# Vision tower block on one core: q's residual by stacked transposes, a block diagonal wp, packed qkv weights, half 0's output and routing under half 1's softmax

**Profile.** The page is one execution under the profiler, slowest core; times in us unless marked ns, Lnnn a source line. Parts: engine busy times, 40 slices in busy tenths (PEclk is TensorE's granted clock), DMA queues, the critical chain, the costliest instruction groups (busy, mean ns, idle before and its releaser), DMA issues.

```text
span 147.9 us, 2551 instructions
## 1 busy us (share of the span) xinstructions
PE 138.1 (93%) x941; PEld 119.8 (81%) x941; DVE 82.5 (56%) x196; ACT 69.0 (47%) x138; POOL 75.2 (51%) x71
## 2 busy tenths in 40 slices
PE   6998889998999998999969999999999999999990
PEld 2698779957885654758648999999999999999890
DVE  1057996787767596645699345537371726421132
ACT  0346651350751065144287694758585765441100
POOL 3062202264372779437179519787877878442000
PEclk9999999999999999855799999999999999999999
DMA  5999990000500050000000131748775615010005
GB/s 165 352 425 408 273 258 20 0 0 2 164 0 0 0 160 7 0 0 2 0 0 0 25 139 29 205 141 238 236 244 168 214 26 196 17 37 25 25 10 155
DMA packets 7336, 16.14 MB, mean 109 GB/s; under 512 B 1020, under 2 KB 3612, under 8 KB 7324
## 3 DMA queue, kind: packets, MB, share of 16 engines
q1 hardware_dynamic: 7324, 15.98, 34.4%
HBM read 14.09 MB, written 0.60 MB: 99 GB/s over the span
## 4 chain that ended last, share of the span: by engine, by line
PE 76%; DVE 13%; issue 3%; POOL 2%; SPq 2%; DMA 1%; ACT 1%
PE ps L376 46%; PE ps L478 27%; DVE x_part_lo L1062 2%; SPq L353 2%; DVE wqkv_lo L1068 2%; DMA y_all<-y 1%; DVE stats L909 1%; DVE w L971 1%; DVE acol L963 1%; POOL w L1182 1%; POOL rstd L1170 1%; PE ps L565 1%; DVE xn L918 1%; DVE h L931 1%; PE ps L411 1%
## 5 line engine op out<-in xcount | busy, mean ns | idle before, releaser
L1194 POOL TENSOR_TENSOR wexp<-raw,wexp 128x768 fp32r<-128x768 f32 (+1 forms) x15 | 38.8, 2588 | 19.3 <-ACT wexp L796 9.7
L478 PE MATMUL ps<-wexp,h_hi 128*120 128x384 f32 x96 | 27.5, 354 | 0.0
L376 PE MATMUL ps<-ei_hi,wexp 128*128 128x240 f32 x96 | 24.3, 278 | 0.3 <-issue 0.3
L478 PE MATMUL ps<-wexp,h_lo 128*120 128x192 f32 x96 | 24.1, 251 | 0.0
L376 PEld LDWEIGHTS ps<-ei_hi,wexp 128*128 128x128 f32 x96 | 18.1, 189 | 0.5 <-issue 0.5
L478 PEld LDWEIGHTS ps<-wexp,h_lo 128*120 128x120 f32 x96 | 17.7, 184 | 0.0
L1054 DVE SCALAR_TENSOR_TENSOR h_lo<-ps,h_hi 128x480 fp32r<-128x480 f32 x24 | 14.7, 653 | 5.3 <-ACT h_hi L809 5.1
L478 PEld LDWEIGHTS ps<-wexp,h_hi 128*120 128x120 f32 x96 | 17.4, 181 | 0.0
L1081 DVE TENSOR_TENSOR y<-ps,y_low 120x384 f32<-120x384 f32 x8 | 4.5, 558 | 22.8 <-ACT y_low L834 22.8
L376 PE MATMUL ps<-filler 128*128 128x512 bf16 x45 | 15.5, 480 | 1.5 <-DVE filler L1083 1.5
L809 ACT ACTIVATE h_hi<-ps 128x480 fp32r<-128x480 f32 x24 | 12.9, 563 | 6.1 <-PE ps L376 6.1
(11 more groups left out here) (131 smaller groups left out, 333.9 us busy)
## 6 DMA issues: line engine op xcount, KB each, us to landing
raw<-wexp_dram SPq DMA_DIRECT2D x8, 576.0 KB, 4.7
raw<-wexp_dram SPq DMA_DIRECT2D x8, 384.0 KB, 3.7
x<-x_dram SPq DMA_DIRECT2D x3, 588.0 KB, 7.0
raw_b<-wexp_b_dram SPq DMA_DIRECT2D x8, 192.0 KB, 4.0
y_all<-y SPq DMA_DIRECT2D x28, 45.0 KB, 2.8
wqkv<-wqkv_dram SPq DMA_DIRECT2D x1, 960.0 KB, 8.8
x<-x_dram SPq DMA_DIRECT2D x2, 294.0 KB, 3.9
out_dram<-res SPq DMA_DIRECT2D x4, 147.0 KB
```

What stands on the lines that cost most here:

```text
L376: return nc.tensor.matmul(o, a, b, start=first, stop=last)
L478: return nc.tensor.matmul(o, a, b, start=first, stop=last, skip_group_check=True)
L1194: nc.gpsimd.tensor_tensor(w[e % 2][:, 1, a:b], raw[:, e % 2, a:b], w[e % 2][:, 0, a:b].bitcast(F32), ALU.subtract).then_inc(done, 1)
```

**Old kernel.**

| what | value |
| --- | --- |
| time, median of 3 runs | 150.14 us (148.24 to 150.5) |
| the profiled execution: time, span | 149.67 us, 147.9 us |
| busy, share of span: TensorE | 138.1 us, 93% |
| VectorE, GpSimd, ScalarE | 82.5 us 56%, 75.2 us 51%, 69.0 us 47% |
| weights read for q, k and v | one transfer of 960.0 KB |
| span from the first expert product to the end | 80.9 us to 147.9 us |

**Task.**

```python
h = patches @ W_lin.T + b_lin                              # 784 x 192
xn = layernorm(h)
q, k, v = heads(xn @ Wqkv.T)                               # 12 heads of 16
alpha = softmax(sum_c(q * w_q) * SCALE, over the 49 tokens)
global_q = sum_n(alpha * q)
beta = softmax(sum_c(global_q * k * w_k) * SCALE, over the tokens)
global_k = sum_n(beta * k)
h = h + (global_k * v) @ Wp.T + bp + q                     # q is added back
x2 = layernorm(h)
probs = softmax(x2 @ w_router)                             # 8 experts
gate, idx = top_k(probs, 2)                                # 30 slots per group and expert
expert_in = dispatch(x2); y = relu(expert_in @ wi) @ wo    # 192 -> 768 -> 192
h = h + combine(y, gate)
```

**Patch.** The weights of q and k for their last 64 features lie side by side, so that one product of 128 output rows gives both; v keeps its own of 64. The zero padding is gone, and the array has 576 columns instead of 960. ScalarE copies a projection out of PSUM with three instructions instead of one, and the last 64 features are laid out by pairs of groups. q's residual is placed by transposes, three for each pair of groups, and the last 64 rows of wp stand twice in a block diagonal matrix of 384 columns, used once for each pair. Half 0's output stands ahead of v of half 1 on TensorE, its norms and routing move between the steps of half 1's softmax, and the bias additions, splits and fills move with them. The routing products read zeros on 64 more partitions.

```diff
-QKV_J = DA + DB + DB + DB
-QKV_W = 3 * QKV_J
+QKV_A = {"q": 0, "k": 2 * DA, "v": 3 * DA}
+QKV_B = {"q": (DA, 2 * DB), "v": (4 * DA, DB)}
+QKV_SPLIT = (slice(0, 2 * DA), slice(2 * DA, 3 * DA), slice(3 * DA, 4 * DA + DB))
+QKV_W = 4 * DA + DB
+B_ROWS = {"q": 0, "k": DB, "v": 0}
...
 _place("wp_a", D)
-_place("wp_b", D)
+_place("wp_b", 2 * D)
 _place("router_a", E)
...
         xn2t_a = sb("xn2t_a", [128, G, S])
-        xn2t_b = sb("xn2t_b", [DB, G, S])
+        xn2t_b = sb("xn2t_b", [128, G, S])
...
         comb7_zero = sem("comb7_zero")
+        xn2t_zero = sem("xn2t_zero")
         comb7_ready = sem("comb7_ready")
...
                     pe.wait_ge(proj_held["q"], half + 1)
-                n = "qkv".index(j)
                 if half == 0:
-                    pe.wait_ge(qkv_lo, 1 if j == "q" else 3)
-                w0 = QKV_J * n
-                t0 = TH * half
-                def product(o, at, tokens, first, last):
-                    hi, lo = (t[:, :, w0 + at:w0 + at + 128] for t in (wqkv_hi, wqkv_lo))
+                    pe.wait_ge(qkv_lo, 1 + "qkv".index(j))
+                tokens = slice(TH * half, TH * half + A_COLS)
+                def product(o, at, width):
+                    hi, lo = (t[:, :, at:at + width] for t in (wqkv_hi, wqkv_lo))
                     x_a, x_b = [t[:, tokens] for t in xnt_a], xnt_b[:, tokens]
-                    mm3(o, (hi[:, 0, :], lo[:, 0, :]), x_a, first, False)
+                    mm3(o, (hi[:, 0, :], lo[:, 0, :]), x_a, True, False)
                     mm(o, hi[:, 1, :], x_b, False, False)
-                    return mm(o, lo[:, 1, :], x_b, False, last)
-                product(a_blocks(bank), 0, slice(t0, t0 + A_COLS), True, True)
-                o = ps[:, bank + 1, 0:B_COLS]
-                product(o, DA + DB, slice(t0, t0 + B_COLS), True, False)
-                product(o, DA, slice(t0 + B_COLS, t0 + A_COLS), False, True).then_inc(proj_ready[j], 1)
+                    return mm(o, lo[:, 1, :], x_b, False, True)
+                last = product(ps[:, bank, 0:A_COLS], QKV_A[j], DA)
+                if j == "v":
+                    pe.wait_ge(proj_held["k"], half + 1)
+                if j in QKV_B:
+                    at, width = QKV_B[j]
+                    last = product(ps[0:width, bank + 1, 0:A_COLS], at, width)
+                last.then_inc(proj_ready[j], 1)
...
-            def out_operands(t, g):
+            def of_pair(t, b):
                 t = t[:].rearrange("p s n -> p (s n)")
-                r, c = DB * (g // 2), A_COLS + g % 2 * S
-                return t[:, g * S:g * S + S], t[r:r + DB, c:c + S], r
+                a = [t[:, g * S:g * S + S] for g in (2 * b, 2 * b + 1)]
+                return a, t[:, A_COLS + b * S:A_COLS + b * S + S]
...
-                bank = OUT_BANK[half]
-                pe.wait_ge(proj_held["v"], half + 1)
-                for g in range(GH):
-                    q_a, q_b, r = out_operands(att[half]["q"], g)
-                    o = ps[0:S, bank + g // 2, g % 2 * D:g % 2 * D + D]
-                    acc(o[:, 0:DA], q_a, const("ident"), g % 2 == 0, False)
-                    acc(o[:, DA:D], q_b, const("ident")[r:r + DB, r:r + DB], False, False)
+                pe.wait_ge(proj_held["q"], half + 1)
+                if half == 0:
+                    pe.wait_ge(att_shift[1], 1)
+                else:
+                    pe.wait_ge(proj_held["v"], 2)
+                def place(o, part, first=False):
+                    nc.tensor.matmul(o, part, const("ident"), start=first, stop=False, is_transpose=True,
+                                     skip_group_check=True)
+                for b in range(2):
+                    o = ps[0:S, OUT_BANK[half] + b, 0:2 * D].rearrange("p (g d) -> p g d", g=2)
+                    q_a, q_b = of_pair(att[half]["q"], b)
+                    for i in range(2):
+                        place(o[:, i, 0:DA], q_a[i], i == 0)
+                    place(o[:, :, DA:D], q_b)
...
-                bank = OUT_BANK[half]
                 pe.wait_ge(u_ready, half + 1)
-                for g in range(GH):
-                    o = ps[0:S, bank + g // 2, g % 2 * D:g % 2 * D + D]
-                    u_a, u_b, r = out_operands(att[half]["w"], g)
-                    acc(o, u_a, const("wp_a"), False, False)
-                    last = acc(o, u_b, const("wp_b")[r:r + DB, :], False, g % 2 == 1)
-                    if g % 2 == 1:
-                        last.then_inc(attn_out, 1)
+                for b in range(2):
+                    o = ps[0:S, OUT_BANK[half] + b, 0:2 * D]
+                    u_a, u_b = of_pair(att[half]["w"], b)
+                    for i in range(2):
+                        acc(o[:, i * D:i * D + D], u_a[i], const("wp_a"), False, False)
+                    acc(o, u_b, const("wp_b"), False, True).then_inc(attn_out, 1)
...
                     mm(o, xn2t_a[:, gg, :], const("router_a"), True, False)
-                    last = mm(o, xn2t_b[:, gg, :], const("router_b", DB), False, True)
+                    last = mm(o, xn2t_b[:, gg, :], const("router_b"), False, True)
                 last.then_inc(router_ready, 1)
...
             logits(0, 1)
+            pe.wait_ge(tables_loaded, 16)
+            residual_q(0)
+            attention_out(0)
             project("v", 1)
-            residual_q(0)
-            pe.wait_ge(tables_loaded, 16)
-            attention_out(0)
+            pe.wait_ge(proj_held["k"], 2)
+            fill(2)
             logits(1, 1)
-            residual_q(1)
-            pe.wait_ge(att_shift[1], 2)
-            fill(3)
-            pe.wait_ge(att_exp[1], 2)
-            fill(5)
             turn2(0)
             turn2(1)
-            fill(2)
-            attention_out(1)
+            pe.wait_ge(proj_held["v"], 2)
+            fill(5, 0)
+            residual_q(1)
+            pe.wait_ge(att_shift[1], 2)
             turn2(2)
             turn2(3)
+            fill(3)
+            pe.wait_ge(xn2t_zero, 1)
             router(0)
             router(1)
-            fill(4)
+            fill(3)
+            attention_out(1)
+            fill(8)
             turn2(4)
             turn2(5)
+            fill(2)
             turn2(6)
...
                 bank = PROJ_BANK[j][half]
+                b_bank = PROJ_BANK["q" if j == "k" else j][half] + 1
                 act.wait_ge(proj_ready[j], half + 1)
-                nc.scalar.activation(quads(att[half][j][:]), blocks(bank), ACT.Copy).then_inc(proj_held[j], 1)
+                if (j, half) == ("k", 0):
+                    act.wait_ge(qkv_lo, 3)
+                held = att[half][j][:].rearrange("p s n -> p (s n)")
+                nc.scalar.activation(held[:, 0:A_COLS], ps[:, bank, 0:A_COLS], ACT.Copy)
+                r = B_ROWS[j]
+                for i in range(2):
+                    src = ps[r:r + DB, b_bank, 0:A_COLS].rearrange("p (b i s) -> p b i s", b=2, i=2)[:, :, i, :]
+                    dst = held[DB * i:DB * i + DB, A_COLS:].rearrange("p (b s) -> p b s", b=2)
+                    last = nc.scalar.activation(dst, src, ACT.Copy)
+                last.then_inc(proj_held[j], 1)
...
             def split_qkv(j):
-                cols = slice(QKV_J * j, QKV_J * j + QKV_J)
+                cols = QKV_SPLIT[j]
                 nc.scalar.activation(wqkv_hi[:, :, cols], wqkv[:, :, cols], ACT.Copy).then_inc(qkv_hi, 1)
             def turned2(g):
-                copy_turned(g, tr2_ready, xn2t_a[:, g, :], xn2t_b[:, g, :], TURN_BANK + g % 2, xn2t_ready, g + 1)
+                copy_turned(g, tr2_ready, xn2t_a[:, g, :], xn2t_b[0:DB, g, :], TURN_BANK + g % 2, xn2t_ready, g + 1)
...
             hold("v", 1)
-            split_in(1)
-            att_exps(1, 1)
             norm_apply(4)
...
             turned2(1)
+            att_exps(1, 1)
+            norm_apply(5)
             split_x(0)
-            norm_apply(5)
-            split_x(1)
             turned2(2)
             turned2(3)
+            split_x(1)
+            route_exps(0)
+            split_in(1)
             turned2(4)
             turned2(5)
-            route_exps(0)
             turned2(6)
...
             def split_qkv(j):
-                cols = slice(QKV_J * j, QKV_J * j + QKV_J)
+                cols = QKV_SPLIT[j]
                 dve.wait_ge(qkv_hi, j + 1)
...
             nc.vector.memset(filler[:], 1.0).then_inc(filler_ready, 1)
+            nc.vector.memset(xn2t_b[DB:128], 0.0).then_inc(xn2t_zero, 1)
             dve.wait_ge(small_loaded, 16)
...
             softmax_shift(0, 1)
+            norm_stats(4)
             softmax_sum(0, 1)
             softmax_mean(0, 1)
-            norm_stats(4)
+            norm_stats(5)
             softmax_shift(1, 1)
-            norm_stats(5)
-            softmax_sum(1, 1)
-            softmax_mean(1, 1)
             dve.wait_ge(tables_loaded, 16)
             nc.vector.tensor_copy(tri[:], const("tri", S)).then_inc(cast_ready, 1)
+            softmax_sum(1, 1)
```

(59 more changed lines are left out.)

**Effect.** Change in run time: -3.6%.

The changed kernel takes 145.19 us (median of 4 runs, 142.89 to 147.26) against 149.62 us before; the ratio is 0.9635, with a 95% interval of 0.9555 to 0.9715, which is about 5.4 us less; the medians themselves lie 4.4 us apart. Some executions of either kernel show a lower granted clock and take longer, and the ratios compare only the runs without that, so a ratio need not be the quotient of two medians. Its profiled execution took 144.79 us with a span of 143.0 us, 4.9 us less than before.

The account below looks back on a forecast made before the run. Before the experts, TensorE's list and the softmax chain were taken to alternate as the bound; the experts are bounded by TensorE. 2.2 + 0.7 + 1.5 - 0.3 + 2.6 = 6.7 us off 150.14 us gave 143.4 us, range 140.8 to 146.8 us.

Parts of the forecast that it names:

- The middle term: Before half 1's second logits: with half 0's output ahead of v and residual by transposes, they start at 46.7 us, saving 2.2 us.
- Half 1's output: TensorE's attention output of half 1, now six products for eight, was to save about 0.7 us.
- The start: Half 0's k waits for the second weight split, with half the work: 1.5 us saved, 0.3 us given back by three copies.
- The routing: Half 0's routing done earlier, with fills around it: 2.6 us saved, part from the clock, part from VectorE's shorter list.
- The losing case: Early norms, transposes and router delay half 1's softmax and output some 3 us, low clock stays: about 151 us; slower, chance 0.03.

**Why the prediction was right on the time and wrong on the cause.**

The main cause of the 5.4 us is that the changed products on TensorE no longer alternate between operands of 128 and of 64 rows. The kernel before, with only its attention outputs and router products made 128 rows deep against zeros, in its old order and with its old number of products, took 143.46 us against 149.01 us. Its ratio, taken as for the result, is 0.9663 (0.9612 to 0.9713); the full change has 0.9638 (0.9578 to 0.9699) measured again. With the outputs alone so changed it took 144.77 us, 0.9769 (0.9695 to 0.9843). The new order with the old operations, on the other hand, gained nothing: 154.09 us against 148.88 us.

How many us are gained depends on TensorE's clock in the runs compared. The two profiled executions had mean granted clocks of 0.963 (before) and 0.959 (changed) and lie 4.9 us apart. At 0.988 the kernel with the 128-row outputs and router took 143.13 to 143.76 us in three of its four runs, and the kernel before 147.02 us in the one run of 13 that had this clock: 3.3 to 3.9 us. Why the shorter kernels had the higher clock more often is not shown.

- **The time.** Predicted were 143.4 us, 6.7 us less, in a range of 140.8 to 146.8 us; measured were 145.19 us, and 144.15 us when measured again. In the profiled executions the 4.9 us are 0.22 us up to the first maximum of half 1's softmax, 2.25 us to the second and 2.43 us from there to the first expert product, where the prediction had 1.2, 2.2 and 3.3 us. The sum was somewhat too large. That it came this near, with terms put down to the wrong cause, is in part luck.
- **The middle term, 2.2 us, by half 0's output standing ahead of v.** The size was right: from the first to the second maximum of half 1's softmax the kernel before took 9.53 us and the changed one 7.28 us. The cause was wrong. With the change's operations in the old order it was 7.03 us, with only the 128-row outputs in the old kernel 7.04 us, and with the new order and the old operations 9.98 us. The order costs 0.25 us here, as VectorE's early norm stands in the chain. The step that failed is that the output must leave its place for the wait to go; it only had to become shorter, since in the old order TensorE, with the new operations, was done 0.77 us before VectorE had the operand.
- **Half 1's output, 0.7 us for six products in place of eight.** The product count was not what made it shorter, and the saving was larger: 16 recorded instructions (8 products) over 128 rows took 2.85 us, 12 instructions (6 products) 2.83 us, and the old ones 4.04 us. Taking the count as the lever is the second step that failed. In the changed kernel's order less of the 1.2 us arrived: TensorE was in the router and a fill until 54.81 us while u was ready at 53.32 us, and the output took 3.60 us in that execution, at granted clocks of 0.79 and 0.87, against 2.76 us measured again at 1.00.
- **The start, 1.5 us less 0.3 us.** This term was mis-sized. Between the kernels only 0.22 us are left at half 1's first maximum, and nothing when measured again (40.71 us against 40.64 us). With the packed projections alone it came 0.86 us earlier. In the change three bias additions of GpSimd had moved onto VectorE's first layer norm and a weight split, which went from 0.67 to 1.22 us and from 0.95 to 1.50 us. With the biases elsewhere both fell back and the first maximum of half 0 came 0.9 us earlier than in the changed kernel; that kernel took 143.14 us, but not beside the changed one, so what it is worth in time is not shown. The Trainium skill, SBUF — State Buffer, section "Who interferes with whom", says that a VectorE instruction with two SBUF inputs contends with a GpSimd instruction that reads SBUF, and that tensor_scalar can enter a mode that contends as well; the two durations agree.
- **The routing, 2.6 us, by half 0's routing done earlier.** From the second maximum of half 1's softmax to the first expert product it was 30.73 us before and 28.30 us with the change (26.64 us measured again). But it was also 26.47 us with the new operations in the old order, and 26.92 us with nothing but the 128-row outputs and router in the kernel before: as a whole the order brought nothing there. It moves time within the stretch. From the second pair's addition to the router's maximum of half 1 the changed kernel took 5.42 us and the new operations in the old order 7.38 us. In front of that the order pays: from u's product to the second pair it took 6.29 us (4.63 us measured again) against 3.70 us, since the router and fills stand ahead of the output. The prediction put part of the term down to the clock, and the two profiles show no gain from it: the changed one still had 0.81 over 60 to 65 us and 0.50 over 65 to 70 us. What the clock can be worth there, another kernel shows: before with packed projections alone, all else behind the softmax unchanged, took 27.89 us for the stretch in an execution with a clock of 1.00 over 60 to 65 us, where the profile of before had 0.68. So up to 2.8 us of this stretch can come and go with the execution.
- **The losing case, 151 us, by delays in strict lists.** It was no idle fear: with the old operations the new order took 154.09 us (148.37 to 155.96). At a mean clock of 0.988 it was 148.37 us against 146.51 us, one run each; the three longer runs had 0.944.

The alternation shows as idle time between weight loads: 2.6 us in half 0's residual and output before, none over 128 rows, with each load at 159 to 166 ns. The Trainium skill, TensorEngine Tiling (Array Packing), section "Key Properties", states that changing the tiling mode drains TensorE. Its section "Available Configurations" lists tiles of 64 rows apart from those of 128. The idle time in these traces is in line with both. That it is a drain, and not another effect of the 64-row operand, no run here separates. Nor was the 64-row operand put back into the changed kernel; the cause is shown by taking it out of the kernel before.

What stays open is whether the reordering costs time at all beside the operations. On one chip the changed kernel took 144.15 us and the new operations in the old order, with half 0's output in 128-row products by single groups, 143.99 us. The new operations wholly in the old order took 143.22 us on another chip.

**What to carry to other kernels.**

Before moving a TensorE block off a path, ask what one of its products costs against an equal one elsewhere in the trace; a wait can go because the work in front got shorter. Where products of 128 and 64 rows alternate, try giving the short ones zeros to 128 rows: here the rows added for nothing cost less than the alternation. A reordering is to be tried alone, as the half of a change that carries the risk. Runs are best compared at the same granted clock, since one kernel's executions differed by several us with it. And GpSimd's movable work is best kept off VectorE's SBUF-to-SBUF instructions that the chain waits on.

**What the runs showed of the hardware.**

- A float32 product with 98 stationary columns and 128 or 64 moving ones cost 0.34 us on average in a series that alternated between 128 and 64 rows (2.73 us for 8) and 0.19 us in one of 128 rows throughout (1.54 us for 8). With 192 moving columns it was 0.50 us and 0.33 us.
- Router products of 8 columns went from 0.27 to 0.17 us start to start per recorded pair.
- Six float32 transposes took 0.65 us, six products of the same shape 1.31 us.
- The changed kernel ran in 142.89 us at a mean granted clock of 1.0 and in 144.79 us at 0.959. In a kernel whose output products fell into a stretch at 0.50 they took 7.05 us instead of 4.04 us.
